# Attention: the weighted sums of the values in three groups a batch, with five buffers of probabilities

### What does this kernel compute?

```python
def _L0_xattn_ref(x_q, x_k, x_v, W_Q, b_Q, W_K, b_K, W_V, b_V, W_O, b_O):
    ...
    H, dk = (N_HEADS, D_K)                 # 16 heads of 16
    Q = (x_q @ W_Q + b_Q).reshape(B, L, H, dk).transpose(0, 2, 1, 3)
    K = (x_k @ W_K + b_K).reshape(B, S, H, dk).transpose(0, 2, 1, 3)
    V = (x_v @ W_V + b_V).reshape(B, S, H, dk).transpose(0, 2, 1, 3)
    scores = jnp.einsum('bhld,bhsd->bhls', Q, K) / jnp.sqrt(jnp.float32(dk))
    attn = jax.nn.softmax(scores, axis=-1)
    ctx = jnp.einsum('bhls,bhsd->bhld', attn, V)
    ctx = ctx.transpose(0, 2, 1, 3).reshape(B, L, H * dk)
    out = ctx @ W_O + b_O
    return out
...
x = x + _L0_xattn_ref(_layernorm(x, axis=-1), ctx_1024, ctx_1024, ...)
```

### Which lines change?

Five buffers of probabilities stand where two stood, and `mix` is called behind three of the seven pairs, for all tiles since the last call: behind tile 3 (tiles 0 to 3), tile 7 (4 to 7) and tile 12 (8 to 12). No unit, score or `Exp` changes its place in its engine's order.

```diff
 CREDIT = 2
+
+MIXED_BEHIND = {3: [0, 1, 2, 3], 7: [4, 5, 6, 7], 12: [8, 9, 10, 11, 12]}
+PROBS = 5
...
-        probs = [sb(f"probs{i}", [P, HEADS * LATENTS]) for i in range(2)]
+        probs = [sb(f"probs{i}", [P, HEADS * LATENTS]) for i in range(PROBS)]
...
-                    pool.wait_ge(probs_used, (b - 1) * NT + CREDIT)
+                    pool.wait_ge(probs_used, (b - 1) * NT + PROBS)
...
-                        nc.scalar.activation(probs[slot][0:rows, :], scores[slot][0:rows, :], ACT.Exp,
+                        nc.scalar.activation(probs[n % PROBS][0:rows, :], scores[slot][0:rows, :], ACT.Exp,
                                              scale=1.0 / HD ** 0.5).then_inc(exp_done, 1)
...
-                act.wait_ge(probs_used, b * NT + NT + CREDIT)
+                act.wait_ge(probs_used, b * NT + NT + PROBS)
...
-                p = probs[(par * NT + t) % 2]
+                p = probs[(b * NT + t) % PROBS]
...
-                    for t in tiles:
+                    for t in MIXED_BEHIND.get(tiles[-1], []):
                         mix(b, par, t)
 
-            pe.sem_inc(probs_used, CREDIT)
+            pe.sem_inc(probs_used, PROBS)
```

### What did one profiled run look like?

One profiled execution on the slowest core, in us unless ns is written; L12 is line 12 of the kernel. 1 busy time (PEld: TensorE's weight loads), 2 busy tenths in 40 slices (PEclk: granted clock), 3 DMA queues, 4 the chain that ended last, 5 costly groups with the idle time before them and its releaser, 6 DMA issues. The chain is left out here.

```text
span 2326.9 us, 65069 instructions
## 1 busy us (share of the span) xinstructions
PE 2122.3 (91%) x28676; PEld 1744.5 (75%) x28676; DVE 1439.7 (62%) x2624; ACT 1240.9 (53%) x1680; POOL 764.2 (33%) x566
## 2 busy tenths in 40 slices
PE   6999999999999999999999999697699986599993
PEld 4898889989989999999999998543133336599993
DVE  4655555555555555555555653546688875688885
ACT  2454555555555555555555555167799971355561
POOL 2223222222222222222222220000799961255551
PEclk8999999999999999999999999798799998699997
DMA  3111111111111111111111110214874422466663
GB/s 99 39 48 38 39 48 42 39 48 42 40 50 41 41 48 45 41 49 40 41 48 40 42 34 5 64 55 168 211 177 138 145 70 87 148 213 223 227 227 122
DMA packets 131138, 195.41 MB, mean 84 GB/s; under 512 B 18116, under 2 KB 109252, under 8 KB 130696
## 3 DMA queue, kind: packets, MB, share of 16 engines
q1 hardware_dynamic: 121832, 174.98, 25.0%
q0 software_dynamic: 4416, 12.06, 1.6%
q10 hardware_dynamic: 4608, 4.20, 0.5%
HBM read 159.61 MB, written 31.59 MB: 82 GB/s over the span
## 5 line engine op out<-in xcount | busy, mean ns | idle before, releaser
L540 DVE TENSOR_REDUCE max_part<-work 128x1 f32<-128x384 f32 (+1 forms) x1024 | 539.2, 570 | 246.1 <-PE work L668 222.7
L603 ACT ACTIVATE probs<-scores 128x1024 f32<-128x1024 f32 (+1 forms) x416 | 423.6, 1026 | 404.7 <-PE scores L693 389.8
L494 POOL TENSOR_TENSOR ctx_lo<-ctx_whole,ctx_hi 128x768 fp32r<-128x768 f32 (+1 forms) x128 | 232.1, 1813 | 1036.1 <-DVE ctx_hi L523 957.7
L535 DVE SCALAR_TENSOR_TENSOR keys_lo<-work,bk,keys_hi 128x384 fp32r<-128x384 f32 (+1 forms) x256 | 162.6, 635 | 263.8 <-ACT keys_hi L582 263.8
L1266 POOL TENSOR_TENSOR decay<-steps_in,xn 128x1024 f32<-128x1024 f32 x126 | 243.5, 1966 | 194.8 <-DMA steps_in<-scratch_results 177.6
L658 PE MATMUL work<-wv_hi,ctx_hi 128*128 128x256 f32 (+1 forms) x832 | 243.2, 292 | 2.1
L687 PE MATMUL scores<-q_hi,keys_hi 64*128 64x256 f32 (+1 forms) x1664 | 242.5, 283 | 0.0
L687 PE MATMUL scores<-q_hi,keys_lo 64*128 64x256 f32 (+1 forms) x1664 | 238.1, 277 | 0.0
L687 PE MATMUL scores<-q_lo,keys_hi 64*128 64x256 f32 (+1 forms) x1664 | 238.1, 277 | 0.0
L707 PE MATMUL acc<-probs,values 128*17 128x64 f32 x13312 | 230.5, 220 | 4.0 <-ACT probs L603 4.0
L658 PE MATMUL work<-wv_hi,ctx_lo 128*128 128x256 f32 (+1 forms) x832 | 233.8, 281 | 0.0
(11 more groups left out here) (234 smaller groups left out, 4615.4 us busy)
## 6 DMA issues: line engine op xcount, KB each, us to landing
xs<-in_w_T SPq DMA_DIRECT2D x46, 1024.0 KB
ctx_whole<-in_ctx_T SPq DMA_DIRECT2D x96, 384.0 KB, 3.2
steps_in<-scratch_results SPq DMA_DIRECT2D x256, 128.0 KB, 2.7
ctx_whole<-in_ctx_T SPq DMA_DIRECT2D x32, 449.0 KB, 3.4
scratch_results<-steps SPq DMA_DIRECT2D x16, 512.0 KB, 2.6
scratch_mixed<-mixed ACTq DMA_DIRECT2D x32, 128.0 KB, 1.7
scratch_z<-z SPq DMA_DIRECT2D x16, 256.0 KB, 3.7
zg<-scratch_z SPq DMA_DIRECT2D x16, 256.0 KB, 3.1
```

The costliest lines, as they stand in the source:

```text
L494: nc.gpsimd.tensor_tensor(ctx_lo[c][:, :, 0:n], s.ctx_whole[c % 2][:, :, 0:n], ctx_hi[c][:, :, 0:n].bitcast(F32), ALU.subtract).then_inc(l ...
L535: nc.vector.scalar_tensor_tensor(keys_lo[par][:, m, start:start + n], bank[:, 0:n], s.bk[:, m:m + 1], keys_hi[par][:, m, start:start + n]. ...
L540: nc.vector.reduce_max(max_part[par][:, place(pair), c:c + 1], bank[:, 0:CHUNKS[c][1]], AX) \
L603: nc.scalar.activation(probs[slot][0:rows, :], scores[slot][0:rows, :], ACT.Exp, scale=1.0 / HD ** 0.5).then_inc(exp_done, 1)
```

### How long did it take before?

| | before |
|---|---|
| median of 3 runs | 2326.55 us (2326.25 to 2328.8) |
| the profiled execution: time, span | 2328.61 us, 2326.9 us |
| TensorE busy in the span | 2122.3 us (91%) |
| VectorE, ScalarE, GpSimd busy | 62%, 53%, 33% |
| stretch of attention, 150 to 1540 us: TensorE busy, granted clock | 1353.43 of 1390.00 us, 0.99 |
| the same stretch: VectorE, ScalarE busy | 769.03 us, 700.88 us |

### What was expected?

TensorE was taken to set the pace in attention, busy 1353.43 of 1390.00 us. Terms of -15 (visits), +7 (VectorE) and -7 us (last batch) sum to -15 us, so 2312 us, range 2303 to 2322 us.

### Did it help?

About level: a run takes 0.34% less time than it did.

| | before | after |
|---|---|---|
| median (8 runs each, same chip) | 2327.4 us (2325.5 to 2331.61) | 2319.53 us (2317.44 to 2322.57) |
| ratio, 95% interval | | 0.9966 (0.9956 to 0.9975) |
| span of the profiled execution | 2326.9 us | 2317.4 us |

The kernel became 7.9 us faster, 0.34%. The predicted time was 2312 us, 15 us faster.

The account below looks back on a forecast made before the run.

Parts of the forecast that it names:

- A visit to the mix has a fixed part of 0.12 us: TensorE in attention: four of seven visits to the mix go in each of 31 batches, 4 x 0.12 x 31, saving 15 us.
- VectorE gives back 0.24 us a batch: Behind tiles 8 and 9, the first reduction of the maxima starts about 0.24 us late behind a cast, costing 7 us.
- Four gaps of ScalarE close in the last batch: Last batch: ScalarE idles 1.88 us at each pair; four of six such gaps close, 4 x 1.8, saving 7 us.
- Five buffers cause no new wait: Exponentials in attention: each finds the buffer of five tiles before already mixed, so no wait is added.
- a longer visit costs only its tiles: TensorE's mix: each visit costs a fixed 0.12 us plus 0.45 us a tile.

### Why was the prediction right in its direction and half short in its size?

The main cause of the gain is the four visits fewer that TensorE pays to the mix in each batch: the undisturbed batch (one without a stall and without a wait for GpSimd) fell from 43.20 to 42.80 us, 12 us over 30 batches, and the last batch from 25.9 to 21.9 us. Five buffers with the mix in its old order gained nothing (2328.2 us). The main cause that only 7.9 us of it arrived is new. Five tiles mixed in one go are 320 instructions in 2.3 us. TensorE's instructions come in blocks of 256, and where a block is used up inside the group the next one is not ready yet: every one of the 15 stalled instructions ran 1.24 to 1.51 us behind the end of its block's packet (the transfer that brings 256 instructions), where the least in the kernel before was 3.49 us. The stalls, and the lower clock behind the first of them, take 15.6 us beyond the undisturbed batches; 6.9 us of waits for GpSimd that stood there before are swallowed. With no group longer than four tiles, and one visit more, no stall was left and the kernel took 2314.8 us.

Point by point:

- **A visit to the mix has a fixed part of 0.12 us.** Right. Four and five tiles in one visit took 1.91 and 2.36 us, so 0.45 us a tile and 0.11 us fixed, as two tiles in 1.02 us and one in 0.57 us had said. Undisturbed batches took 43.20, 42.93 and 42.80 us with seven, four and three visits, 0.09 to 0.13 us a visit after all that was given back. The Trainium skill, "TensorEngine Tiling (Array Packing)", section Key Properties, says that a change of the tiling mode drains TensorE. The fixed part agrees with that in direction; the page gives no price for it. That the whole 0.11 us is spent on the change of tiling, as the prediction has it, no run shows.
- **VectorE gives back 0.24 us a batch, 7 us in all: behind tiles 8 and 9 its reductions start late, behind a cast; elsewhere nothing.** Too much there. The cast did push the six reductions back, by 0.16 us, but they then took 3.32 us and not 3.46 us and caught up: the stretch from the first maximum to the next values grew from 2.87 to 2.92 us. Behind tiles 0 and 1, counted as nothing, the first maximum came 0.29 us behind the values and not 0.20 us, waiting for VectorE to empty the keys (keys_lo). Together about 0.1 us a batch, 3 to 4 us and not 7 us.
- **Four gaps of ScalarE close in the last batch, 7 us.** Mechanism right, size too large: 4.0 us. A gap without a mix is 0.39 us where nothing else disturbs it, those that keep a mix grew from 1.88 to 2.03 us, and the copy of the sums waits 1.36 us and not 0.76 us, as five tiles are mixed at the very end. Part of the rest is the clock: the stall just ahead of this batch was followed by 3.2 us at the lower level of TensorE's clock. With no group of five, and so no such stall and a shorter mix at the end, the batch gained 4.9 us although it closes one gap less.
- **Five buffers cause no new wait.** Right: in the changed kernel every wait over 0.15 us ahead of an exponential is for scores, none for a buffer.
- **The step that failed: that a longer visit costs only its tiles.** The sum read a visit as 0.12 us and 0.45 us a tile, however many tiles. It looked at what TensorE waits for, data and semaphores, and not at how its instructions arrive. A visit of five tiles with a stall of 1.66 us in it took 4.29 us, and 2.36 us without one. Every one of the 15 stalls ends at the same place in a block of 256 instructions. 128 empty instructions ahead moved them from batches 0 to 5 and 22 to 30 to batches 8 to 20, and without a group of five they were gone.
- **A term that the sum left out.** Before, in four batches TensorE waited 1.6 us for the masked queries, because GpSimd adds the bias first. These waits were in the trace, as time put down to "issue", and the sum did not have them. In these batches GpSimd's work begins 0.66 us behind the start of the last group, before the change and after it, and the next maxima wait for it. That last group is now 2.36 us and not 0.57 us, and the mix of 1.02 us ahead of those maxima is gone, so GpSimd has 0.77 us more. That alone takes the wait from 1.6 to 0.83 us; 0.80 to 0.84 us was measured where no stall comes ahead of it. In the changed kernel the stalls in the same four batches cover the rest.

That 2319.5 us still lies between the 2303 and 2322 us of the forecast is partly luck: the stalls alone were as large as the whole gain that was forecast, and nearly half of them fell on waits that the sum did not have either. Over the profiled executions the parts are -12.0 us for undisturbed batches, -4.0 us for the last batch and +8.6 us for disturbed ones; the unchanged work behind attention differs by another 2.6 us, which is taken for variation between executions.

### What carries over to other kernels?

Gathering small matmuls of another tiling into fewer, longer visits pays a fixed part for each visit saved, but read how many instructions a visit holds and how long it lasts: groups of 320 instructions in 2.3 us outran the fetch here, while groups of at most 256 in 1.9 us did so once, by 0.18 us. Why the border lies just there no run shows. Where a stall is put down to "issue", number the instructions: the same rest modulo 256 at every stall points to the fetch, and a few empty instructions ahead are a cheap test. Two waits in a row hide each other, so taking the later one away, or judging it, needs a run in which the first is gone.

### What did the runs show of the hardware?

- In the kernel before, no block of TensorE's instructions in attention took less than 4.9 us, and none made it wait. In the changed kernel the fetch of a block mostly began 0.4 to 1.4 us after the one before it was begun, moved for about 1 us, and the stalled instruction ran later still: ahead of the one at 1427.31 us the packet went from 1424.92 to 1425.86 us. What fills that last 1.44 us (1.24 to 1.51 us over the 15 stalls) stays open.
- After two of the 15 stalls, the first (1.65 us) and the last (1.66 us), the granted clock fell although TensorE worked again. The windows view of the changed kernel behind a stall of 1.42 us, at 1382.59 us, and behind the last; columns: window, its length, busy us and instructions of TensorE, its weight loads, VectorE, ScalarE and GpSimd, granted clock, DMA share, GB/s:

```profile
1384.00:1388.00 4.00, 4.00 (x36) 3.75 (x33) 0.68 (x2) 3.13 (x4) 2.40 (x3) 1.00 0.10 33
1428.80:1432.00 3.20, 3.20 (x30) 3.02 (x28) 0.00 (x0) 2.04 (x2) 0.00 (x0) 0.51 0.15 46
```

  0.51 is the lower of the two levels, 1.2 of 2.4 GHz, so behind the stall of 1.66 us TensorE lost about 1.6 us more of its work in the 3.2 us that followed. Four waits for GpSimd of 1.6 us in the kernel before were not followed by a fall, and neither were four of 1.7 us in the kernel with four groups. So the length of a wait alone does not decide it; what does stays open.
- An empty semaphore increment took TensorE about 0.15 us when 128 stood in a row: they ran from 39.05 to 58.76 us.
